# Attention of a DiT block: row maxima turned by the vector engine and spread by the scalar engine, head outputs packed by DMA, and softmax sums spread by DMA

### What does this kernel compute?

```
B, L, C = (32, 256, 288); H = 16; D = C // H      # D = 18
FF = 4 * C                                        # 1152
ada = silu(c) @ W_ada + b_ada
shift_msa, scale_msa, gate_msa, shift_mlp, scale_mlp, gate_mlp = split(ada, 6)
h = layernorm(x) * (1 + scale_msa) + shift_msa
qkv = h @ W_qkv + b_qkv                           # 16 heads of 18
scores = einsum('blhd,bmhd->bhlm', q * D**-0.5, k)
o = einsum('bhlm,bmhd->blhd', softmax(scores), v) # then to (B, L, C)
x = x + gate_msa * (o @ W_proj + b_proj)
h = layernorm(x) * (1 + scale_mlp) + shift_mlp
x = x + gate_mlp * (gelu(h @ W_fc1 + b_fc1) @ W_fc2 + b_fc2)
```

### Which lines change?

- The maxima of four pairs stand in one tile. The vector engine transposes it (`mt`), and the scalar engine copies the maxima, each to one of four rows of `ql` (partitions 64 to 67), in 8 copies per half (`mb`). A row of `kl` is -1 for its own pair and 0 for the others. `s` contracts over these rows too, which are zero by then: a DMA writes zeros to them with each load of a half.
- `st` uses one matmul of 512 columns for both heads of a pair where two of 256 stood.
- `pv` makes eight heads in one bank, and the scalar engine copies that out once for each half.
- The output rows go to DRAM (`ow`) and come back packed for the projection (`or`). The sums go through their own DMAs (`sr`), a reciprocal on the vector engine (`rcp`), DRAM (`sw`), and a broadcast read (`rr`) that spreads each over 18 partitions. The vector engine then multiplies (`om`), and the scalar, vector and GpSimd engines split the result in its high and low parts.
- `mt`, `on` and `ot` are gone from TensorE, and the orders of all engines are new.
- The rows of `w_proj` are packed as two tiles of 126 and the rest.

```diff
-KH = 2 * KS
-KM = KH + 2
+MXR = 64
+HB = MXR + PAIRS // 2
+KM = HB + KS
...
-GROUPS = 4
-MXW = 64 + 4 * GROUPS
-READS = 8
+READS = 13
+O_READS = 6
+TH = 7
+OT = TH * D
+O_REM = [(0, 2 * OT, 2 * D), (64, 2 * OT, 2 * D), (2 * D, 2 * OT, D), (64 + 2 * D, 2 * OT + D, D)]
+O_ONES = [3 * D, 64 + 3 * D]
+OREM = 64 + 3 * D + 1
 
...
 PE_ORDER = [
-    ("st", -1, 7), ("qk", 1, 2), ("fc1", -2, 0), ("mt", 0, 1), ("on", -1, 2), ("st", 0, 0), ("fc1", -2, 1),
-    ("s", 0, 4), ("pv", -1, 3), ("v", 1, 0), ("fc1", -2, 2), ("s", 0, 5), ("st", 0, 1), ("v", 1, 1), ("fc1", -2, 3),
-    ("on", -1, 3), ("mt", 0, 2), ("fc1", -2, 4), ("fc2", -2, 0), ("s", 0, 6), ("ot", -1, 0), ("xt", 2, 0),
-    ("fc2", -2, 1), ("st", 0, 2), ("s", 0, 7), ("ot", -1, 1), ("xt", 2, 1), ("pv", 0, 0), ("proj", -1, 0),
-    ("mt", 0, 3), ("on", 0, 0), ("fc2", -2, 2), ("proj", -1, 1), ("s", 1, 0), ("st", 0, 3), ("fc2", -2, 3),
-    ("qk", 2, 0), ("s", 1, 1), ("st", 0, 4), ("pv", 0, 1), ("mt", 1, 0), ("st", 0, 5), ("fc2", -2, 4), ("on", 0, 1),
-    ("lt", -1, 0), ("s", 1, 2), ("qk", 2, 1), ("st", 0, 6), ("fc2", -2, 5), ("lt", -1, 1), ("pv", 0, 2), ("s", 1, 3),
+    ("fc2", -3, 2), ("pv", -1, 1), ("s", 0, 4), ("fc2", -3, 3), ("st", 0, 0), ("v", 1, 0), ("fc2", -3, 4),
+    ("lt", -2, 0), ("s", 0, 5), ("st", 0, 1), ("v", 1, 1), ("lt", -2, 1), ("fc2", -3, 5), ("s", 0, 6), ("st", 0, 2),
+    ("xt", 2, 0), ("fc1", -2, 0), ("st", 0, 3), ("s", 0, 7), ("xt", 2, 1), ("fc1", -2, 1), ("pv", 0, 0), ("s", 1, 0),
+    ("fc1", -2, 2), ("qk", 2, 0), ("s", 1, 1), ("fc1", -2, 3), ("fc1", -2, 4), ("st", 0, 4), ("s", 1, 2),
+    ("qk", 2, 1), ("fc2", -2, 0), ("st", 0, 5), ("s", 1, 3), ("fc2", -2, 1), ("st", 0, 6), ("proj", -1, 0),
+    ("qk", 2, 2), ("st", 0, 7), ("proj", -1, 1),
 ]
 
 ACT_ORDER = [
-    ("lt", -2, 0), ("qk", 1, 1), ("st", -1, 6), ("lt", -2, 1), ("pv", -1, 2), ("st", -1, 7), ("mt", 0, 1),
-    ("qk", 1, 2), ("st", 0, 0), ("fc1", -2, 0), ("fc1", -2, 1), ("v", 1, 0), ("pv", -1, 3), ("fc1", -2, 2),
-    ("fc1", -2, 3), ("mt", 0, 2), ("v", 1, 1), ("fc1", -2, 4), ("st", 0, 1), ("ot", -1, 0), ("xt", 2, 0),
-    ("ot", -1, 1), ("st", 0, 2), ("pv", 0, 0), ("mt", 0, 3), ("xt", 2, 1), ("st", 0, 3), ("qk", 2, 0), ("st", 0, 4),
-    ("pv", 0, 1), ("mt", 1, 0), ("st", 0, 5),
+    ("oh", -2, 0), ("oh", -2, 1), ("st", -1, 5), ("st", -1, 6), ("qk", 1, 2), ("st", -1, 7), ("mb", 0, 0),
+    ("pv", -1, 1), ("st", 0, 0), ("v", 1, 0), ("lt", -2, 0), ("st", 0, 1), ("lt", -2, 1), ("v", 1, 1), ("st", 0, 2),
+    ("xt", 2, 0), ("st", 0, 3), ("fc1", -2, 0), ("fc1", -2, 1), ("xt", 2, 1), ("mb", 0, 1), ("fc1", -2, 2),
+    ("pv", 0, 0), ("qk", 2, 0), ("fc1", -2, 3), ("fc1", -2, 4), ("st", 0, 4), ("qk", 2, 1),
 ]
...
 SYNC_ORDER = [
-    ("qkr", 0, 2), ("qkr", 0, 3), ("qkr", 0, 4), ("mx", -1, 1), ("qkr", 0, 5), ("qkr", 0, 6), ("qkr", 0, 7),
-    ("qkr", 0, 8), ("store", -4, 0), ("mx", -1, 2), ("qkr", 0, 9), ("qkr", 0, 10), ("res", -2, 0), ("qkr", 0, 11),
-    ("qkw", 0, 3), ("qkw", 0, 4), ("qkr", 0, 12), ("ln1_stats", 3, 0), ("qkr", 0, 13), ("qkr", 0, 14),
-    ("qkr", 0, 15), ("mx", -1, 3), ("qkr", 0, 16), ("qkr", 0, 17), ("qkr", 0, 18), ("qkr", 0, 19), ("qkr", 0, 20),
-    ("qkw", 1, 0), ("qkr", 0, 21), ("mx", 0, 0), ("qkr", 0, 22), ("qkr", 0, 23), ("qkw", 1, 1), ("qkw", 1, 2),
-    ("qkr", 1, 0), ("qkr", 1, 1),
+    ("qkr", 0, 10), ("qkr", 0, 11), ("or", -2, 1), ("qkr", 0, 12), ("or", -2, 2), ("or", -2, 3), ("store", -4, 0),
+    ("rr", -2, 1), ("rr", -2, 2), ("qkr", 0, 13), ("rr", -2, 3), ("qkr", 0, 14), ("rr", -2, 4), ("rr", -2, 5),
+    ("or", -2, 4), ("qkr", 0, 15), ("or", -2, 5), ("qkr", 0, 16), ("res", -2, 0), ("ow", -1, 0), ("sr", -1, 0),
+    ("qkr", 0, 17), ("qkr", 0, 18), ("ow", -1, 1), ("qkr", 0, 19), ("ln1_stats", 3, 0), ("qkr", 0, 20),
+    ("qkr", 0, 21), ("qkw", 1, 0), ("qkr", 0, 22), ("qkr", 0, 23), ("qkr", 0, 24), ("qkw", 1, 1), ("qkr", 0, 25),
+    ("qkw", 1, 2), ("or", -1, 0), ("qkw", 1, 3), ("qkw", 1, 4), ("sw", -1, 0), ("qkr", 1, 0), ("qkr", 1, 1),
+    ("qkr", 1, 2), ("qkr", 1, 3), ("sr", -1, 1), ("ow", -1, 2), ("qkr", 1, 4), ("qkr", 1, 5), ("qkr", 1, 6),
+    ("qkr", 1, 7), ("qkr", 1, 8), ("ow", -1, 3), ("sw", -1, 1), ("qkr", 1, 9), ("rr", -1, 0),
 ]
 
...
             def qkr(b, n):
 
-                half, w, i, r = n // 12, n // 6 % 2, n // 3 % 2, n % 3
+                half, m = n // READS, n % READS
                 slot, use = half_use(b, half)
-                if n % 12 == 0:
+                if m == 0:
                     for c in range(0, 3) if half == 0 else range(2, QK_TILES):
                         sp.wait_ge(qk_stored[c], 16 * (b + 1))
                     if use == 0:
@@ -380,22 +416,81 @@
                     else:
                         before = b * HALVES + half - SLOTS
                         sp.wait_ge(st_full, PAIRS * (before // HALVES) + HP * (before % HALVES + 1))
+                if m == 12:
+                    if use == 0:
+                        sp.sem_inc(qk_rows[slot], 16)
+                    else:
+                        sp.wait_ge(zeros_stored, 16)
+                        sp.dma_start(ql[MXR:MXR + HP, slot, :, :, :].rearrange("p i j l -> p (i j l)").bitcast(F32),
+                                     zero_dram).then_inc(qk_rows[slot], 16)
+                    return
+                w, i, r = m // 6, m // 3 % 2, m % 3
                 part = ((0, 0, 1), (0, 1, 0))[w][r]
                 c0 = half * HALF_ROWS + (w * 2 + i) * D * HP
-                rows = slice(KS * i + D * r, KS * i + D * (r + 1))
-                to = ql[rows, slot, i, :, :] if w == 0 else kl[rows, slot, :, :]
+                row = (0, HB)[i] + D * r
+                to = ql[row:row + D, slot, i, :, :] if w == 0 else kl[row:row + D, slot, :, :]
                 sp.dma_start(to.rearrange("p j l -> p (j l)").bitcast(F32),
                              qk_dram[b % 2, part, c0:c0 + D * HP, :].rearrange("(d j) l -> d (j l)", j=HP)
                              ).then_inc(qk_rows[slot], 16)
 
-            def mx_out(b, gr):
-
-                sp.wait_ge(mt_drained, GROUPS * b + gr + 1)
-                slot, _use = half_use(b, gr // 2)
-                j0 = 2 * (gr % 2)
-                for i in range(2):
-                    sp.dma_start(ql[KH + i:KH + i + 1, slot, i, j0:j0 + 2, :].bitcast(F32),
-                                 mxs[64 + 2 * i:66 + 2 * i, gr % 2, :].bitcast(F32)).then_inc(mx_rows[gr % 2], 16)
+            def ow(b, n):
+
+                half, q = n // 2, n % 2
+                sp.wait_ge(turn_drained, HALVES * b + half + 1)
+                if n == 0 and b >= 2:
+                    sp.wait_ge(o_rows[b % 2], 32 * (b // 2))
+                    sp.wait_ge(o_rem_rows[b % 2], 16 * len(O_REM) * (b // 2))
+                sp.dma_start(o_dram[b % 2, half, :, q], on_sb[:, q, :]).then_inc(o_stored[half], 16)
+
+            def sum_read(b, half):
+
+                wait(sp, rc_ready, HALVES * (b - 1) + half + 1)
+                sp.wait_ge(turn_drained, HALVES * b + half + 1)
+                sp.dma_start(sums[P // 2 * half:P // 2 * (half + 1), :],
+                             on_sb[D:P:VB, :, :].rearrange("c q l -> c (q l)").rearrange("c (x i) -> c x i", i=VB)
+                             ).then_inc(sums_loaded[half], 16)
+
+            def rc_write(b, half):
+
+                sp.wait_ge(rc_ready, HALVES * b + half + 1)
+                if half == 0 and b >= 2:
+                    sp.wait_ge(rc_rows[b % 2], 32 * (b // 2))
+                    sp.wait_ge(rc_rem_rows[b % 2], 16 * len(O_REM) * (b // 2))
+                sp.dma_start(r_dram[b % 2, half].rearrange("c q (x i) -> (c q x) i", i=VB),
+                             rc[P // 2 * half:P // 2 * (half + 1), :]).then_inc(rc_stored[half], 16)
+
+            def o_place(dst, dst_rem, n):
+
+                if n < 2:
+                    return dst[0:OT, n, :], TH * n, TH
+                r0, w0, nr = O_REM[n - 2]
+                return dst_rem[r0:r0 + nr, :], w0 // D, nr // D
+
+            def rc_read(b, n):
+
+                if n == 0:
+                    wait(sp, o_scaled, 2 * b)
+                    sp.wait_ge(rc_stored[0], 16 * (b + 1))
+                    if b == 0:
+                        sp.wait_ge(consts, FIRST_SET)
+                if n == 1:
+                    sp.wait_ge(rc_stored[1], 16 * (b + 1))
+                to, h0, nh = o_place(rcb, rcb_rem, n)
+                src = r_dram[b % 2].rearrange("f c q l -> (f c q) l")[h0:h0 + nh].unsqueeze(1).broadcast_to([nh, D, L])
+                sp.dma_start(to, src).then_inc((rc_rows if n < 2 else rc_rem_rows)[b % 2], 16)
+
+            def o_read(b, n):
+
+                if n == 0:
+                    wait(sp, a_full, A_USES * (b - 1) + USE_PROJ + NT)
+                    sp.wait_ge(o_stored[0], 32 * (b + 1))
+                    if b == 0:
+                        sp.wait_ge(consts, FIRST_SET)
+                if n == 1:
+                    sp.wait_ge(o_stored[1], 32 * (b + 1))
+                to, h0, nh = o_place(ol_raw, orem_raw, n)
```

(217 more changed lines are left out.)

117 lines of the change are left out of this document (73 added, 44 removed), and 14 rows, old and new, of tables (DVE_ORDER, POOL_ORDER).

### What did one profiled run look like?

One profiled execution on the slowest core, in us unless ns is written; L12 is line 12 of the kernel. 1 busy time (PEld: TensorE's weight loads), 2 busy tenths in 40 slices (PEclk: granted clock), 3 DMA queues, 4 the chain that ended last, 5 costly groups with the idle time before them and its releaser, 6 DMA issues.

```text
span 1313.4 us, 29412 instructions
## 1 busy us (share of the span) xinstructions
PE 1276.1 (97%) x11079; PEld 1163.0 (89%) x11079; DVE 876.3 (67%) x2085; ACT 717.5 (55%) x1165; POOL 476.6 (36%) x522
## 2 busy tenths in 40 slices
PE   6889999999999999999999999999999999999996
PEld 5668999999999999999999999999999999999886
DVE  4587766666677676667666677666666666766642
ACT  3266565556555555556555655555565655555541
POOL 2013334343333334333434333333433333433344
PEclk9999999999999999999999999999999999999998
DMA  8343333333243333334333333343333433333210
GB/s 255 121 133 109 117 121 114 112 107 118 91 133 114 115 105 106 112 111 130 111 109 108 115 96 127 115 120 106 101 121 100 132 111 112 98 110 93 84 39 19
DMA packets 83081, 146.07 MB, mean 111 GB/s; under 512 B 12471, under 2 KB 51417, under 8 KB 82942
## 3 DMA queue, kind: packets, MB, share of 16 engines
q1 hardware_dynamic: 82942, 144.18, 35.0%
HBM read 96.31 MB, written 47.30 MB: 109 GB/s over the span
## 4 chain that ended last, share of the span: by engine, by line
PE 93%; DVE 3%; ACT 1%; DMA 1%; issue 1%; SPq 1%; POOL 0%; POOLq 0%; ACTq 0%; DVEq 0%
PE x_bank L479 10%; PE a_bank L589 10%; PE score_bank L509 9%; PE st_bank L537 9%; PE turn_bank L548 9%; PE b_bank L589 8%; PE b_bank L603 6%; PE b_bank L605 6%; PE b_bank L604 6%; PE a_bank L570 5%; PE x_bank L492 5%; PE score_bank L522 2%; PE a_bank L457 2%; PE turn_bank L556 2%; PE a_bank L460 1%; PE x_bank L457 1%
## 5 line engine op out<-in xcount | busy, mean ns | idle before, releaser
L836 DVE TENSOR_REDUCE mx<-score_bank 128x2 f32<-128x512 f32 x512 | 337.7, 686 | 198.9 <-PE score_bank L509 196.7
L666 ACT ACTIVATE e<-st_bank 128x1024 f32<-128x1024 f32 x256 | 262.8, 1026 | 111.8 <-PE st_bank L537 107.8
L972 POOL TENSOR_TENSOR gl<-gl_raw,gh 128x512 fp32r<-128x512 f32 (+1 forms) x160 | 188.5, 1179 | 182.6 <-DVE gh L899 182.6
L603 PE MATMUL b_bank<-w,gh 128*128 128x288 f32 x576 | 176.5, 306 | 0.7 <-DVE tmp L905 0.6
L509 PE MATMUL score_bank<-kl,ql 108*128 108x256 f32 x1024 | 171.5, 289 | 2.1 <-ACT mxs L660 2.1
L537 PE MATMUL st_bank<-ql,kl 110*128 110x256 f32 x1024 | 170.1, 288 | 0.6 <-ACT e L666 0.5
L605 PE MATMUL b_bank<-w,gl 128*128 128x288 f32 x576 | 170.5, 296 | 0.0
L604 PE MATMUL b_bank<-w,gh 128*128 128x288 f32 x576 | 170.3, 296 | 0.0
L509 PEld LDWEIGHTS score_bank<-kl,ql 108*128 108x128 f32 x1024 | 141.1, 190 | 15.8 <-issue 15.8
L537 PEld LDWEIGHTS st_bank<-ql,kl 110*128 110x128 f32 x1024 | 140.3, 190 | 4.9 <-issue 1.1
L548 PE MATMUL turn_bank<-e,ve 128*32 128x256 f32 x2048 | 137.5, 386 | 0.0
(11 more groups left out here) (145 smaller groups left out, 2591.1 us busy)
## 6 DMA issues: line engine op xcount, KB each, us to landing
qk_rows<-qst SPq DMA_DIRECT2D x128, 256.0 KB, 2.5
ql<-qk_rows SPq DMA_DIRECT2D x384, 72.0 KB
kl<-qk_rows SPq DMA_DIRECT2D x384, 72.0 KB
gate<-gates SPq DMA_DIRECT2D x32, 432.0 KB, 4.8
xin<-in_x SPq DMA_DIRECT2D x32, 288.0 KB, 3.0
x<-in_x SPq DMA_DIRECT2D x32, 288.0 KB, 3.3
out<-x SPq DMA_DIRECT2D x32, 288.0 KB, 3.4
qk_rows<-qst SPq DMA_DIRECT2D x32, 128.0 KB, 4.9
```

Source lines behind the costliest of these rows:

```text
L603: nc.tensor.matmul(b_bank[:, 0:C], gh[:, cols], w2[:, 0, f, :], start=(f == 0), stop=False)
L666: nc.scalar.activation(e[:, j % 4, :, :, :].rearrange("p i u l -> p (i u l)"), st_bank[:, :, :, :].rearrange("p i u l -> p (i u l)"), ACT. ...
L836: nc.vector.tensor_reduce(mx[:, b % 2, :, col:col + 1], score_bank[i][:, :].rearrange("p (t l) -> p t l", t=NT), AX.X, ALU.max).then_inc(s ...
L972: nc.gpsimd.tensor_tensor(gl[:, cols], g[:, cols], gh[:, cols].bitcast(F32), ALU.subtract).then_inc(g_lo, 1)
```

### What were the times without the change?

| what | value |
|---|---|
| time, median of 3 runs | 1312.5 us (1309.87 to 1312.69) |
| profiled execution, its own time | 1315.15 us |
| span of the profile | 1313.4 us |
| TensorE matmul busy | 1276.1 us (97%) |
| VectorE busy | 876.3 us (67%) |
| ScalarE busy | 717.5 us (55%) |
| GpSimd busy | 476.6 us (36%) |
| mean granted TensorE clock | 0.996 of full speed |

### What was expected?

The prediction took TensorE to bound the kernel: 1312 us, less 105 for transposes taken off it, plus 15 for waits and uncovered chain at start and end, gives 1222 us, with a range of 1195 to 1260.

### Faster or slower?

The kernel now needs 5.1% less time.

The changed kernel takes 1245.05 us (median of 4 runs, 1241.05 to 1248.95) against 1312.11 us for the kernel before (median of 4, 1309.87 to 1312.69). The ratio is 0.9492, with a 95% interval of 0.9459 to 0.9525: 67 us less.

The account below looks back on a forecast made before the run.

Parts of the forecast that it names:

- TensorE sets the time: Steady stretch, 400 to 800 us: TensorE busy for all 400 us, with slack on VectorE (277 us of work) and ScalarE (228).
- The rival of the prediction: Each sample: SyncE's queue or eight small copies hold TensorE over 3.4 us, giving about 1330 us; chance of slower 0.09.
- 3.4 us of TensorE per sample for the transposes: Transposes taken off TensorE: 0.96 us for mt, 0.88 on, about 0.6 ot, some 0.1 at each of ten places.
- The wider st gives little: st matmuls on TensorE: widening gives little, since time goes by columns (256 take 0.12 us, 288 take 0.133).
- 105 us over 31 samples: Whole kernel: the 3.4 us saved on TensorE per sample comes to 105 us over about 31 samples.
- 5 us at start and end and some 10 us of waits in the steady state: Added time: some 5 us of uncovered chain at start and end; steady-state waits of 0.2 to 0.5 us per sample.

### Why was the prediction right, and where its sum was off?

**What made the kernel faster is that TensorE no longer makes transposes.** TensorE was busy in every microsecond of the steady stretch, before and after, so each thing taken off it shortened the kernel by just its own time. With as many transposes put back on TensorE as dead work, whose results nothing reads, the changed kernel went from 1245.05 to 1304.53 us: 59.5 of the 67 us were gone again. The time was forecast at 1222 us in a range of 1195 to 1260; it came to 1245.05. The mechanism was right; the terms of the sum were not, and some of their errors offset each other by luck.

**TensorE sets the time: right.** From 400 to 800 us it was busy for 400.00 us in both kernels, while the vector engine rose from 277 to 311 us and the scalar engine from 228 to 300. The rival of the prediction was that the transfer queue or the eight small copies ahead of an exponential would hold TensorE for more than 3.4 us per sample. They hold it for nothing once the pipeline is full. The projection stands almost a sample's work behind the pv whose output it needs, and that covers the way through DRAM.

**3.4 us of TensorE per sample for the transposes: mis-sized.** The dead transposes measured 2.20 us per sample. The prediction charged each of ten places with a burst of its own and a slower burst behind it. In the kernel before, `mt` (the turn of the maxima) and `on` (the turn of four heads' output) stand side by side in three of four cases:

```profile
153.98 0.38 PE L522 MATMUL score_bank<-ident,mx 128*68 128x128 f32 x2
154.21 0.38 PE L556 MATMUL turn_bank<-ident,ots 128*128 128x128 f32 x2
154.34 0.72 PE L537 MATMUL st_bank<-ql,kl 110*128 110x256 f32 x4
154.90 0.28 PE L589 MATMUL b_bank<-xh,w 128*128 128x256 f32 x1
```

Both together take 0.36 us, not 0.46, and share one slowed burst (0.56 us). The fourth `on` and both bursts of `ot` (the turn back of the whole output) stand next to transposes that stay, and share their slowed burst too.

**The wider st gives little: right, but pv was left out.** Two matmuls of 512 columns take 0.47 us and four of 256 take 0.48. That pv runs 32 matmuls in one burst instead of two of 16 was not in the sum at all. With the old bursts of st and pv the changed kernel took 1268.66 us, 0.70 us per sample more. Its rows put this on the two entries to and exits from pv that the merging saves. The two measured parts, 2.20 and 0.70, make 2.90 of the 3.08 us that a sample got shorter. So the 3.4 us came near to 3.08 partly by luck: the transposes were taken too large, and the bursts of pv left out.

**105 us over 31 samples: 96.** The product that makes v comes once per sample in a fixed place and so serves as a mark. The 27 samples between those of samples 4 and 31 got 27 times 3.08 us shorter, 83.1 us in all. At that rate 31 samples are worth 95.5 us, an estimate, as the first four can't be read apart from the delays there.

**5 us at start and end and some 10 us of waits in the steady state: the wrong way round.** Here the sum was off most. There are no waits in the steady state. The start, up to the v product of sample 4, is 8.1 us longer although it should have four samples' saving in it (12.3 us), which makes up to 20.4 us of new delay, and the end is 5.8 us longer: 26 us in place of 5. The 20.4 us are an upper estimate: with as many dead transposes put back, the way from the v product of sample 0 to that of sample 4 took 3.8 us longer and not four times 2.20 us. Put together, 95.5 - 20.4 - 5.8 gives the 69 us by which the two profiled executions differ. The waits that did not come (10 us) offset the rate that was too high (10 us), which was luck; the 21 us of start and end are what the forecast lacked.

- At the start part of it is TensorE's clock. The granted clock was 0.67 from 40 to 60 us and 0.81 from 60 to 80 us, where the kernel before had 1.00 in both: in parts of these stretches it was 0.50, the lower of its two levels (1.2 of 2.4 GHz). Idle times of 1.3 and 1.5 us, with a burst of two transposes between them, stood ahead of the drop at 47 us:

```profile
43.84 0.40 PE L566 MATMUL x_bank<-ident,xn 128*96 128x128 f32 x2 [1.28 <-ACT xl_raw L729]
45.68 0.74 PE L615 MATMUL score_bank<-kl,ql 122*128 122x256 f32 x4 [1.45 <-DMA kl<-qk_rows]
```

  The kernel before had the first of them too (1.28 us) and kept its clock; the changed one had also been at 0.50 from 34 to 40 us. What sets off the drop is therefore not shown. With 14 and 30 dead transposes in idle times of sample 0 the granted clock was 0.91 and 1.00, and from sample 0 to sample 4 the start took 3.7 us less. The Trainium skill says in "TensorE: Matmul & The Clock Gate", Part 4 (PE-mode transpose), that the full clock doesn't engage for transposes, which don't count as activity in the same way. This case's trace does not bear that out, and the measurement decides here: while the 30 transposes ran (58.8 to 62.2 us), and behind them, the granted clock was 1.00.
- Another part is order in the transfer queue: the rows of zeros, for which the scores of the first samples waited, was issued behind a wait for an earlier sample's output. "DMA: Bandwidth & Descriptors" of the Trainium skill (section "Anatomy of one DMA — SWDGE (gpsimd) path") says that DMA engines don't wait on semaphores and that such a wait is made by the issuing sequencer before dispatch, and this case's trace agrees: the chain has the landing of the output at 99.00 to 103.75 us, and the zeros (L424) follow at 104.60.

```profile
99.00 4.75 DMA o_rows<-on
103.77 0.78 SPq L493
104.60 0.48 SPq L424
```

  With the zeros moved ahead of the wait, the way from the v product of sample 1 to that of sample 4 took 1.9 us less, and 1.8 us less when the idle times were filled too.
- Up to about 13 us of the delay at the start stay open. Leaving out eight small transfers for each of the first four samples as well gave 1.1 us, so it is not these. The queue is not cleared by this: the chain of that kernel still runs through it from 84.8 to 105.5 us. Its trace also shows waits for exponentials and copies in many places, and its clock was not full either (0.83 from 100 to 120 us, where the kernel before had 1.00).
- At the end the way through DRAM shows. This is the chain of the changed kernel there (start us, us, what):

```profile
1186.90 1.91 PE turn_bank L644 x32
1188.83 0.59 ACT on L775
...
1191.07 4.18 DMA o_rows<-on
1195.27 0.77 SPq L493
...
1197.93 4.16 DMA rcb<-r_rows
1202.11 0.69 DVE ol_raw L972
...
1203.22 4.24 POOL gl L1095 x3
1207.46 1.42 POOL ol L1082
1208.92 1.22 PE a_bank L658 x7
```

From the end of the last pv to the projection it is 20.1 us (1188.8 to 1208.9), of which two landings are 8.3 and GpSimd, which has other work first, 5.7. In the kernel before it was 9.0 us (1268.2 to 1277.2). Other work covers most of both: TensorE is idle for 5.0 of the 20.1 us and for 1.2 of the 9.0. Of the 5.8 us by which the end grew, 3.1 are idle time of TensorE and 2.7 are busy time, as the new orders leave it more work behind the v product of sample 31 (96.6 us against 93.9). That is read from the traces, and no run took it apart.

### What carries over to other kernels?

Where one engine is busy in every microsecond of the steady state, the worth of moving work off it is that work's distance in the timeline times the number of steady iterations. The long way around on other engines and queues cost nothing there in this kernel, as the order leaves almost an iteration between. Count the neighbours as they stand, since bursts of one kind side by side share the cost of the switch (0.36 us for two and one slowed burst behind them), and count every burst that the change merges. Price the filling and the emptying of the pipeline by themselves: there the new links of the chain are paid at least in part (up to 20 us at the start and 6 us at the end here), and the clock can fall as well (3.2 us here).
